# A third GpSimd low part in the layer-1 loop of a DLRM tower, with one row copied to PSUM for its product

## The edit

SPLIT_COLS grows from 23 to 26 banks per block. GpSimd takes a third low part, of (1,2), and a larger one of (1,0). The factor row of (1,3) is copied by ScalarE into the layer-1 accumulator of the block before (out1[1 - b]), between the two high pieces of (1,2), once that accumulator is pooled. So that it is pooled in time, TensorE does the split part of (1,3) ahead of the half-turn and the whole part of (0,0), and ScalarE pools layer 1 behind (1,0) and (1,1), layer 0 behind (1,2) and (1,3). GpSimd's low part of (1,0) waits for the half-turn's low part; the gather reads its indices straight from `rows`.

```diff
+COPY_LATE_AT = FULL_STEP.index((1, 3)) - 1
-SPLIT_COLS = {(0, 0): 4 * BANK, (1, 0): 5 * BANK, (1, 1): 9 * BANK // 2, (1, 2): 9 * BANK // 2, (1, 3): 5 * BANK}
-FAR_COLS = {(1, 0): 3 * BANK, (1, 3): 7 * BANK // 2}
-NEAR = (1, 1)
+SPLIT_COLS = {(0, 0): 4 * BANK, (1, 0): 5 * BANK, (1, 1): 6 * BANK, (1, 2): 11 * BANK // 2, (1, 3): 11 * BANK // 2}
+FAR_COLS = {(1, 0): 7 * BANK // 2, (1, 2): 7 * BANK // 2, (1, 3): 7 * BANK // 2}
+NEAR, LATE = (1, 1), (1, 3)
...
+        late = [out1[1 - b][:, :].rearrange("p (t n) -> p t n", t=1) for b in range(2)]
...
@@ gpsimd
-                if last == 4 and c + 1 < NB:
-                    wait(pool, gather_done[1 - g], (nth_of(c + 1, j, 2) - 1) * 64)
-                    pick(k + 1, 1 - g)
...
-                        in_offset=bass.IndirectOffsetOnAxis(ap=idx_now[g][:, s:s + 1], axis=0),
+                        in_offset=bass.IndirectOffsetOnAxis(ap=rows[:, 4 * k + s:4 * k + s + 1], axis=0),
...
-                    gather(c + 4, j, 0, 1)
+                    gather(c + 4, j, 0, 2)
                 if is_far(c, (1, 0)):
+                    if c + 2 < NB:
+                        pool.wait_ge(turn_lo_ready, at(c + 2, j) - DIRECT + 1)
                     far_low(at(c, j), *slots(c, 1), (1, 0))
                 if c + 4 < NB:
-                    gather(c + 4, j, 1, 4)
+                    gather(c + 4, j, 2, 4)
+                if is_far(c, (1, 2)):
+                    far_low(at(c, j), *slots(c, 3), (1, 2))
@@ vector
+                    elif x == LATE and 0 < c < NB - 1:
+                        dve.wait_ge(late_ready, k)
+                        product(sslot, late[b], rot[c % ROTS])
@@ tensor
+                    if before and x[0] == 0:
+                        split_before()
                     if x[0] == 0 and c + 1 < DIRECT:
                         pairs(c + 1, acc, start=True)
                     elif x[0] == 0:
...
                     whole_part(x, index, slot, sslot, acc)
-                    if before:
...
+                    if before and x[0] == 1:
+                        split_before()
@@ scalar
                     nc.scalar.copy(prod_hi[slot][:, 0:first], split_prod[sslot][:, 0:first]).then_inc(far_hi_ready, 1)
+                if late_row:
+                    copy_late(*late_row)
                 c = slice(first, SPLIT_COLS[x])
...
+            def copy_late(k, b, nth):
+
+                h = LATE[1]
+                act.wait_ge(hid_loaded[b][h], nth * HID_DMAS[h] * 16)
+                act.wait_ge(sums1_ready, k)
+                nc.scalar.copy(late[b][:, 0, :], hid[b][:, h, :]).then_inc(late_ready, 1)
...
-            POOL1_AT = {1: (0, 7), 3: (7, 10), 4: (10, BS)}
+            POOL1_AT = {1: (0, 8), 2: (8, BS)}
             RELU0_AT = 2
-            POOL0_AT = {2: (0, 5), 3: (5, 11), 4: (11, BS)}
+            POOL0_AT = {3: (0, 8), 4: (8, BS)}
...
-                    high_part(unit_index(k, pos), slot, sslot, x, is_far(c, x))
+                    high_part(unit_index(k, pos), slot, sslot, x, is_far(c, x),
+                              (k, b, nth_of(c, j, 2)) if pos == COPY_LATE_AT and 0 < c < NB - 1 else None)
```

More of the change, by code:

```diff
@@ L84, in is_far @@
 def is_far(c, x):
-    return x in FAR_COLS and c + (x == (1, NHT - 1)) < NB - 1
+    return x in FAR_COLS and (c > 0 or x != (1, 2)) and c + (x == (1, 3)) < NB - 1
+FARS = [(c, x) for c in range(NB) for x in FULL_STEP if is_far(c, x)]
 def fars(k, x):
-    return 2 * k + (1 if x == (1, 0) else 2)
+    return FARS.index((k, x)) + 1
 def slots(c, pos):
@@ L125, in build_tower @@
         rows = sb("rows", [P, NB * 4], i32)
-        idx_now = [sb(f"idx_now{g}", [P, 4], i32) for g in range(2)]
         gathered = [sb(f"gathered{g}", [P, 4 * D]) for g in range(2)]
@@ L194, in build_tower @@
         rows_ready = sem("rows_ready")
-        idx_ready = sem("idx_ready")
         gather_done = [sem(f"gather_done{g}") for g in range(2)]
@@ L210, in build_tower @@
         near_ready = sem("near_ready")
+        late_ready = sem("late_ready")
         first_loaded = sem("first_loaded")
@@ L411, in _ @@
                                     ALU.add).then_inc(rows_ready, 1)
-            def pick(k, g):
-                nc.gpsimd.tensor_copy(idx_now[g][:, :], rows[:, bass.ds(k * 4, 4)]).then_inc(idx_ready, 1)
             def gather(c, j, first=0, last=4):
@@ L421, in gather @@
                     wait(pool, store_done[g], (nth - 1) * 32)
-                    pool.wait_ge(idx_ready, k + 1)
-                if last == 4 and c + 1 < NB:
-                    wait(pool, gather_done[1 - g], (nth_of(c + 1, j, 2) - 1) * 64)
-                    pick(k + 1, 1 - g)
                 for s in range(first, last):
@@ L439, in _ @@
             pool.wait_ge(rows_ready, 1)
-            pick(0, 0)
             gather(0, None)
@@ L727, in step, with split_before @@
                     acc = out1[b] if x[0] == 1 else layer0_acc(c)
+                    def split_before():
+                        kb, far = (k - 1, is_far(c - 1, before[0])) if pos == 0 else (k, is_far(c, before[0]))
+                        split_part(before[0], index - 1, before[2], before[3], before[1],
+                                   fars(kb, before[0]) if far else None)
+                    if before and x[0] == 0:
+                        split_before()
                     if x[0] == 0 and c + 1 < DIRECT:
@@ L736, in step @@
                     whole_part(x, index, slot, sslot, acc)
-                    if before:
-                        kb, far = (k - 1, is_far(c - 1, before[0])) if pos == 0 else (k, is_far(c, before[0]))
-                        split_part(before[0], index - 1, before[2], before[3], before[1],
-                                   fars(kb, before[0]) if far else None)
+                    if before and x[0] == 1:
+                        split_before()
                     before = x, acc, slot, sslot
@@ L757, in _, with high_part @@
         def _(act):
-            def high_part(index, slot, sslot, x, far=False):
+            def high_part(index, slot, sslot, x, far=False, late_row=None):
                 act.wait_ge(prod_ready, index + 1)
@@ L858, in step @@
                         pool1(k - 1, nb, *POOL1_AT[pos], unit_index(k, 0))
-                if order is LAST_STEP:
-                    pool1(k - 1, nb, *POOL1_AT[US - 1], unit_index(k, 0))
             steps(act, step)
```

## What the kernel has to compute

```python
e = jnp.stack([tbl_f[ids[:, f]] for f in range(32)], axis=1)      # (1024, 32, 64)
def cin_layer(h, x0, W, b):                                        # x0 is e
    z = jnp.einsum('bhd,bmd->bhmd', h, x0).reshape(bsz, H * M, d)
    return relu(jnp.einsum('bcd,oc->bod', z, W) + b[None, :, None])
out0 = cin_layer(e, e, W0, b0)                                     # 128 rows, K = 32*32
direct1 = cin_layer(out0[:, :64, :], e, W1, b1)                    # 128 rows, K = 64*32
z = jnp.sum(jnp.concatenate([out0[:, 64:, :], direct1], axis=1), axis=-1)
h = jnp.concatenate([z, dense_ctx], axis=1)
h = relu(h @ W_top1 + b_top1); h = relu(h @ W_top2 + b_top2)
y = h @ W_top3
```

## Baseline

| | |
|---|---|
| median of three runs | 2095.55 us |
| profiled execution, its span | 2095.21 us, 2093.4 us |
| busy: PE, DVE, ACT, POOL | 98%, 97%, 76%, 63% of the span |
| granted TensorE clock | 0.997 |
| PE, one bank: whole, split (start to start in the timeline) | 0.86 us, 0.70 us |
| PE, the two half-turn matmuls of a block | 0.47 us |
| DVE, one product of 128 x 4096 | 4.41 us |
| DVE, low part: 768, 1024, 2048, 2304 columns | 0.95, 1.46, 2.28, 2.55 us |
| POOL, low part: 1536, 1792 columns | 3.51, 4.08 us |
| ACT, copy of 128 x 1024 to PSUM | 1.01 us |

### Profiler output for the unedited kernel

The page is one execution under the profiler, slowest core; times in us unless marked ns, Lnnn a source line. Parts: engine busy times, 40 slices in busy tenths (PEclk is TensorE's granted clock), DMA queues, the critical chain, the costliest instruction groups (busy, mean ns, idle before and its releaser), DMA issues.

```text
span 2093.4 us, 23482 instructions
## 1 busy us (share of the span) xinstructions
PE 2055.0 (98%) x7116; PEld 1311.5 (63%) x7116; DVE 2027.9 (97%) x784; ACT 1590.7 (76%) x4938; POOL 1329.1 (63%) x450
## 2 busy tenths in 40 slices
PE   3999999999999999999999999999999999999999
PEld 1666666666666666666666666666666666666664
DVE  4999999999999999999999999999999999999992
ACT  2778778778778778778778778778778778778774
POOL 4667667667667667667667667667667667666210
PEclk9999999999999999999999999999999999999999
DMA  6787677777677677677777677777776677677640
GB/s 192 181 198 163 173 188 161 173 188 161 172 190 160 172 188 161 173 189 161 173 188 160 173 189 159 174 190 156 175 190 157 174 191 156 174 191 157 165 89 1
DMA packets 163520, 351.98 MB, mean 168 GB/s; under 512 B 24609, under 2 KB 84769, under 8 KB 163266
## 3 DMA queue, kind: packets, MB, share of 16 engines
q1 hardware_dynamic: 155202, 342.09, 68.1%
q0 software_dynamic: 8192, 8.40, 1.6%
HBM read 187.34 MB, written 12.59 MB: 96 GB/s over the span
## 4 chain that ended last, share of the span: by engine, by line
PE 92%; DVE 3%; issue 2%; DMA 1%; ACT 1%; POOL 1%; SPq 0%; DVEq 0%; POOLq 0%; ACTq 0%
PE out L594 89%; DVE prods L491 2%; PE out L667 1%; DVE low L518 1%; DMA gathered<-table,idx_now 1%; PE out L714 1%; POOL gathered L427 1%; DMA hid<-act 0%; ACT out L801 0%; PE out L703 0%; PE out L717 0%; PE out L696 0%; PE spare L703 0%; PE spare L696 0%; ACT prod_hi L763 0%
## 5 line engine op out<-in xcount | busy, mean ns | idle before, releaser
L594 PE MATMUL out<-prods,w_sb 128*128 128x512 f32 (+1 forms) x2304 | 998.9, 574 | 33.3 <-DVE prods L499 21.2
L436 POOL TENSOR_TENSOR low<-prods,prod_hi 128x1536 fp32r<-128x1536 f32 x125 | 474.3, 3794 | 605.6 <-ACT prod_hi L763 605.6
L491 DVE TENSOR_TENSOR prods<-rot,hid 128x4096 f32<-128x4096 f32 x193 | 851.2, 4410 | 5.2 <-DMA hid<-act 5.2
L427 POOL DMA_INDIRECT gathered<-table,idx_now x256 | 785.7, 3069 | 60.0 <-issue 53.0
L594 PEld LDWEIGHTS out<-prods,w_sb 128*128 128x128 f32 x2304 | 433.2, 190 | 433.0 <-issue 361.3
L518 DVE TENSOR_TENSOR low<-prods,prod_hi 128x2304 fp32r<-128x2304 f32 (+3 forms) x320 | 630.8, 1972 | 2.1 <-ACT prod_hi L765 2.0
L765 ACT CAST prod_hi<-prods 128x2304 fp32r<-128x2304 f32 (+3 forms) x320 | 515.9, 1612 | 139.3 <-PE out L594 103.9
L594 PE MATMUL out<-prod_hi,w_hi 128*128 128x512 f32 (+1 forms) x1536 | 616.7, 469 | 3.0 <-DVE low L518 2.8
L491 DVE TENSOR_TENSOR prods<-rot,spare 128x4096 f32<-128x4096 f32 x126 | 555.2, 4406 | 5.4 <-ACT spare L777 5.4
L594 PE MATMUL out<-low,w_hi 128*128 128x512 f32 (+1 forms) x1536 | 489.3, 386 | 0.0
L763 ACT CAST prod_hi<-prods 128x1536 fp32r<-128x1536 f32 x125 | 197.2, 1578 | 302.9 <-PE out L594 300.2
(11 more groups left out here) (54 smaller groups left out, 513.6 us busy)
## 6 DMA issues: line engine op xcount, KB each, us to landing
rot<-xs SPq DMA_DIRECT2D x256, 512.0 KB, 7.3
hid<-act SPq DMA_DIRECT2D x128, 512.0 KB, 7.8
hid<-act SPq DMA_DIRECT2D x256, 256.0 KB, 7.7
base<-xs SPq DMA_DIRECT2D x64, 512.0 KB, 6.3
xs<-gathered SPq DMA_DIRECT2D x64, 128.0 KB, 7.0
stack<-turn_hi SPq DMA_DIRECT2D x124, 64.0 KB
stack<-turn_lo SPq DMA_DIRECT2D x124, 64.0 KB
gathered<-table,idx_now POOLq DMA_INDIRECT x256, 7.5
```

The lines of the kernel that those rows point to most:

```text
L427: nc.gpsimd.indirect_dma_start(out=gathered[g][:, s * D:(s + 1) * D], out_offset=None, in_=table, in_offset=bass.IndirectOffsetOnAxis(ap=i ...
L436: nc.gpsimd.tensor_tensor(low_prod[sslot][:, c], split_prod[sslot][:, c], prod_hi[slot][:, c].bitcast(fp32), ALU.subtract).then_inc(far_lo ...
L491: nc.vector.tensor_tensor(prod[sslot], tiles[:, :, :], factor.to_broadcast([P, NT, N]), ALU.mult).then_inc(prod_ready, 1)
L594: return nc.tensor.matmul(acc[:, at_col:at_col + z.shape[-1]], w, z, start=start, stop=stop)
```

## A guess before measuring

VectorE bounds the kernel before, TensorE nearly as full; afterwards a new loop of 14.7, 10.1 and 9.8 us, together 34.6, 3.1 more per block, adds 190 us over 61 blocks: 2285 us, range 2230 to 2315.

## Timing with the edit

Change in run time: +11.3%.

The changed kernel takes 2332.16 us (median of four runs, 2330.55 to 2333.14) against 2095.26 us: ratio 1.113, 95% interval 1.111 to 1.115. It is 237 us slower. The forecast was 2285 us with a range up to 2315 us: the direction held, the size was too small.

A forecast was written before the change was run, and what follows sets the result against it.

The forecast's parts named there:

- TensorE's high-part gate: On ScalarE: the high part of (1,1) already waits for TensorE; the row up to the late copy runs behind it.
- VectorE's own row: From the (1,3) product to the (1,3) low part: 11.1 us, less 1.3 for (1,2)'s shorter low part, 9.8 us.
- The first part of the sum: (1,3) low part to (1,1) high part: 12.8 us plus 1.1 low part, 0.5 half-turn, 0.35 split bank, 14.7 us.
- The second: (1,1) high part to late copy's end: 4.8 us, pooled rows and copy 2.7, far piece 1.6, late copy 1.0; 10.1.
- rounded down to 3.1: Whole loop against a block of the kernel before: 34.6 us, 3.1 more than now, +190 us over 61 blocks.
- The way to the other side: ScalarE reaches the late copy before VectorE needs it, VectorE's saving stands, about 2058 us; faster by over 0.2%: 6%.
- the 30.8 that the forecast counted: Block time if VectorE's saving of some 0.7 us stood alone, from 31.42 us: about 30.8 us.
- a cost of 1.1 us in TensorE's waiting for the low part of (1,3): TensorE before the layer-0 unit: the (1,3) low part itself adds 1.1 us to the loop.
- 0.5 us in the half-turn behind it: On TensorE: the half-turn matmuls move behind the wait for the (1,3) low part, adding 0.5 us to the loop.

## Review

### Why the kernel became slower, and why the forecast was too low

**The main cause.** Each block now passes through a closed chain in which the engines wait for each other in turn. VectorE makes the product of (1,3). The low parts of that unit follow: ScalarE's far piece, GpSimd's low part, and VectorE's, which ends 1.08 us behind GpSimd's. TensorE then does the split part of (1,3), the half-turn, the whole parts of (0,0) and (1,0) and the split part of (0,0). ScalarE follows with the high part of (1,1), the copy of base, relu, eight pooled rows, the far piece of (1,2) and the late copy, and only then can the next (1,3) product start. With TensorE at full clock this takes 34.83 us, where VectorE's work alone took 31.43 us a block before. 61 blocks at 3.40 us are 207 of the 237 us. The proof is the run in which only the copy of base (0.95 us) moved from ahead of the late copy to behind it: the block became 0.96 us shorter, and the kernel took 2250.00 us instead of 2332.16.

**What the forecast had right.** It said that the late copy closes a loop with TensorE's high-part gate, that VectorE and TensorE would both wait, and it put the loop at 34.6 us. Its parts were 14.7 us from the low part of (1,3) to the high part of (1,1), 10.1 from there to the end of the late copy, and 9.8 from the (1,3) product to its low part; measured 15.13, 9.90 and 9.80. TensorE and VectorE fell to 91% and 87% busy.

**Where it was too small: the low part of (1,3).** The forecast priced it at 1.1 us; it took 1.53 to 1.59. It starts before GpSimd's low part of the same unit is done, and ends 1.08 us after it (GpSimd in the changed kernel, and VectorE):

```profile
1062.87 4.09 POOL L432 TENSOR_TENSOR low<-prods,prod_hi 128x1792 fp32r<-128x1792 f32 x1 [3.09 <-ACT prod_hi L771]
...
1066.45 1.59 DVE L517 TENSOR_TENSOR low<-prods,prod_hi 128x1024 fp32r<-128x1024 f32 x1
```

GpSimd ends at 1066.96, VectorE at 1068.04. So the forecast had one link of the loop wrong: it went through VectorE's own row (the low part of (1,2), the product of (0,0), the low part of (1,3)), but that way alone would have been done about 0.46 us earlier (1066.45 and the 1.13 us that 1024 columns take undisturbed). The way through GpSimd was the later one. The kernel before shows the same meeting, in its low part of (1,0) (VectorE and GpSimd):

```profile
1004.47 1.42 DVE L518 TENSOR_TENSOR low<-prods,prod_hi 128x1024 fp32r<-128x1024 f32 x1
...
1001.29 3.51 POOL L436 TENSOR_TENSOR low<-prods,prod_hi 128x1536 fp32r<-128x1536 f32 x1 [7.18 <-ACT prod_hi L763]
```

VectorE ends 1.09 us after GpSimd there (1004.80 to 1005.89), and the table of the kernel before has 1.46 us for 1024 columns, not 1.1. The first part of the sum was therefore 0.4 us too small. The second was 0.2 us too large, and the difference of 34.6 and 31.4 was rounded down to 3.1: together 0.3 us a block, some 17 us.

**Where a term was missing: TensorE's clock.** The forecast took TensorE's durations from a kernel in which it hardly waited, at full clock (0.997), and put nothing on the clock, though it said that TensorE would wait. This is the step that took the time out of the range: without the 24 us worked out here the kernel would, by estimate, have come to about 2308 us, below the upper end of 2315. After the change TensorE is idle for 2.22 us before the whole part of (1,3), and in 37 of 61 blocks its clock then falls for a while (0.55 to 0.67 granted in the 3.8 us behind the wait, 1.00 in the others); such a block takes 35.50 us instead of 34.83. The mean is 35.22, so this costs 0.39 us a block, 24 us. With the base copy moved the idle time is 1.27 us, the granted clock in the same place is 1.00 in the block looked at and 0.997 over the run, and no block is of the longer kind. The 207 and 24 us leave 6 us for the first and last blocks.

**The way to the other side.** The forecast named as the other way out that ScalarE might reach the late copy before VectorE needs it, for 2058 us. It did not (VectorE waited 2.26 us), and even without any wait the third low part would not have brought that time: with the base copy and the relu behind the late copy and TensorE's old order, VectorE has no gap left and the kernel still takes 2185.28 us, 90 more than before. In that run the low parts of (1,3) and (1,0) on VectorE take 2.00 and 2.12 us from their start to the next operation's, where the same sizes take 1.13 and about 0.87 us when GpSimd is not at work: 2.1 us a block, without which VectorE's work would be 30.7 us a block, near the 30.8 that the forecast counted. That removing these two stretches would bring 2058 us was not tried.

**TensorE's order.** The forecast saw a cost of 1.1 us in TensorE's waiting for the low part of (1,3) and 0.5 us in the half-turn behind it. With the old order put back, and nothing else, the block took 33.87 us and the kernel 2247.55 us, 85 us less; 58 us of this is the loop (0.96 us a block) and the rest the clock, which did not fall. The gain is less than those 1.6 us, because with the late copy still in place TensorE has work without a gap from the (1,3) product to the split part of (0,0), the half-turn among it in either order. So waiting for the low part cost only the 0.71 us of idle time that the trace shows and some 0.25 us around it. Without the late copy the new order was even of use: there it saved 53 us.

### What to carry to other kernels

When a helper's operation is put on an engine that is already gated by another, write down the closed chain through all the engines and add it up from the trace, block to block; here every engine was less than full, and the sum of the chain set the time. In such a chain a piece that is not needed yet should stand behind the one that is waited for, but check what stands next in the row: the second piece moved gained nothing, since the far piece of the following unit waited behind it. Price an operation from a row in which its neighbour is at work as it will be after the change, not from the same operation alone. And when an engine is going to wait where it had been full, allow for its clock, and look at which operations of VectorE and GpSimd can stand side by side before giving GpSimd more.

### What the runs showed of the hardware

- VectorE's low part and GpSimd's low part, both with two inputs in SBUF, made hardly any headway side by side: the one that started later ended nearly its own whole time behind the other. VectorE's 1024 columns (1.13 us undisturbed) ended 1.08 us behind GpSimd's end in the changed kernel, 1.09 us behind it without the late copy and 1.09 us behind it in the kernel before, whether they had started 0.3, 0.5 or 3.9 us before that end. In the other direction GpSimd's part (4.0 to 4.1 us undisturbed) ended 3.85 us behind a VectorE product that it had met running.
- A VectorE product of which one input is in PSUM does not hold GpSimd up: beside it GpSimd's 1792 columns took 4.0 to 4.1 us, and the product its 4.42. That is what the late copy buys: 182 us with TensorE's old order. The Trainium skill states the rule on the page "SBUF — State Buffer", section "SBUF: two separate sides": the port pair of GpSimd and VectorE is an exclusive lock that whoever starts first keeps for the whole instruction, and VectorE takes it when it has two SBUF inputs. The numbers above agree.
- After an idle time of TensorE of 2.22 us the granted clock was 0.56 in one block and 1.00 in the next; after one of 1.27 us it was 1.00, and in that run the 61 blocks took 33.86 to 33.89 us but for one of 34.10. With both pieces of ScalarE's row moved TensorE had an idle time of 1.65 us in each block, and the granted clock was 0.996 in the mean.
